# A top-k threshold search by two bits a round, with the weight split and the first expert product moved into attention

### Which function is being tuned?

```python
x = layernorm(x + attention(x))          # 16 heads of 8 on the first 128 channels, causal softmax
# first feed-forward: each of 16 experts takes its TOP = 2048 / 16 = 128 tokens; one shared expert_w
S = softmax(xf @ router_w + router_b)    # 2048 x 16
G, idx = top_k(S.T, 128)
out = xf[idx] @ expert_w + expert_b
x = layernorm(x + scatter_add(G * out))
x = layernorm(x + scan(sigmoid(gates), tanh(values)))   # gates, values = x @ W.T + b
# second feed-forward: rms norm, 8 experts of 128 (2 chosen per token) and one shared expert
x = layernorm(x + sum_e w_e * (silu(h @ w_gate[e]) * (h @ w_up[e])) @ w_down[e] + shared)
```

### What was edited?

The search takes two bits in each of 15 rounds: three thresholds are tried at once, the lower two counted on VectorE and the third on ScalarE by the sum of signs. The 30 bits are taken as 16 upper ones (as whole numbers), and then 14 lower ones as a fraction. The tables of steps are made on GpSimd at the start. The rounded part of the weights is made on ScalarE and the remainder on GpSimd during attention, three rows a step, from weights that are loaded one expert at a time into two buffers. The product with `expert_w` is made in slot 8 of each step of attention, through the two `misc` banks. The remainder of W1 moves from VectorE to GpSimd.

```diff
@@ constants
+Y_SLOT = 8
+SPLIT_SLOTS = (6, 7, 8)
+ROWS = 27
-BITS = 30
+BITS, LOW = 30, 14
+ROUNDS, FIRST_LOW = BITS // 2, (BITS - LOW) // 2
-MISC = 12
+MISC = 14
@@ attention: order of the uses of the two misc banks
-        NMT, QKV0, QKV1, FILL2, FILL3, XT, LG, OT0, OT1, FILL0, FILL1, INT = range(MISC)
+        NMT, QKV0, QKV1, FILL2, FILL3, XT, LG, OT0, OT1, Y0, Y1, FILL0, FILL1, INT = range(MISC)
@@ attention, sync: loads by expert, in place of six loads at the start
+            def expert_in(e):
+                if e >= 2:
+                    sp.wait_ge(wlo_ok, 3 * (e - 1))
...
+                sp.dma_start(w_in[:, e % 2, 0], gate.rearrange("(k p) f -> p k f", p=P)).then_inc(ld_e[e], 16)
...
             for b in range(NB):
                 sp.wait_ge(nmT_sb, b + 1)
...
+                expert_in(b + 1)
@@ attention, gpsimd, in each step (weights_low: a 128x256 subtraction; add_bias: a 128x512 addition)
+                for r in rows_of(s):
+                    weights_low(r)
...
+                if 0 <= s - 3 < NB:
+                    add_bias(s - 3)
@@ attention, scalar, in each step (weights_high: a rounding copy of 128x256)
+                    if k == Y_SLOT and has(Y0):
+                        for t in range(TT):
+                            y0_out(s - 3, t)
...
+                    if k in SPLIT_SLOTS:
+                        for r in rows_of(s)[SPLIT_SLOTS.index(k):SPLIT_SLOTS.index(k) + 1]:
+                            weights_high(r)
@@ attention, tensor
+            def y0_tile(b, t):
+                free_bank(b - ahead[Y0], Y0 + t)
...
+                for k in range(2):
+                    mm = pe.matmul(misc[(Y0 + t) % 2][:, 0:C], xT[:, b % 2, k, t * P:(t + 1) * P], m.e0w[:, k, :],
+                                   start=(k == 0), stop=(k == 1))
+                mm.then_inc(y0_ps, 1)
...
+                    if k == Y_SLOT and has(Y0):
+                        for t in range(TT):
+                            y0_tile(s - 3, t)
@@ rest_of_layers, scalar
+            def count(r):
+                act.wait_ge(cand_ok, r)
...
+                values = upper if r < FIRST_LOW else fine
+                    act.activation(junk[:, :], values[:, :], ACT.Sign, bias=thresholds(r)[:, 3:4],
+                                   accum_out=cnt[:, 2:3]).then_inc(counted_a, 1)
+            count(0)
...
             for k in range(2):
                 act.wait_ge(w1_ps, k + 1)
                 act.copy(w1T_hi[:, k, :].bitcast(F32R), mm[k][:, :]).then_inc(w1_sb, 1)
+                act.copy(w1T[:, k, :], mm[k][:, :]).then_inc(w1_sb, 1)
+                count(k + 1)
...
+            for r in range(3, ROUNDS):
+                count(r)
@@ rest_of_layers, vector
-            for r in range(BITS):
-                bit = 1 << (BITS - 1 - r)
...
-                dve.tensor_scalar(over[:, :, :].rearrange("p j t -> p (j t)"),
-                                  prob[:, :, :].rearrange("p j t -> p (j t)"), cand[:, :].bitcast(F32), None,
-                                  ALU.is_ge, ALU.add, accum_out=cnt[:, 0:1]).then_inc(counted, 1)
-                if r < 3 * (E1 + 1):
-                    dve.tensor_copy(row(w_hi, r).bitcast(F32R), row(m.w, r)).then_inc(whi_ok, 1)
...
-                v = tick(dve.tensor_scalar(flip[:, :], tr[1][:, r % 2:r % 2 + 1], float(TOP), float(bit), ALU.is_lt,
-                                           ALU.mult))
...
-                dve.scalar_tensor_tensor(cand[:, :], flip[:, :], bit >> 1, cand[:, :], ALU.bitwise_xor,
-                                         ALU.bitwise_xor).then_inc(cand_ok, 1)
+            for r in range(ROUNDS):
+                now, then = thresholds(r), thr[:, (r + 1) % 2, :]
...
+                for j in range(2):
+                    w = dve.tensor_scalar(above[:, j, :], values[:, :], now[:, 1 + j:2 + j], None, ALU.is_ge, ALU.add,
+                                          accum_out=cnt[:, j:j + 1])
+                w.then_inc(counted, 1)
...
+                v = tick(dve.scalar_tensor_tensor(pre[:, :], m.sign[:, :], now[:, 0:1], m.fans[:, r + 1, :], ALU.mult,
+                                                  ALU.add))
+                dve.wait_ge(totals, r + 1)
+                v = tick(dve.scalar_tensor_tensor(met[:, :], tr[1][:, 4 * (r % 2):4 * (r % 2) + 3], 1.0, need[:, :],
+                                                  ALU.mult, ALU.is_ge, accum_out=kth[:, :]))
+                dve.wait_ge(dve_c, v)
+                dve.scalar_tensor_tensor(then, m.step[:, r, :], kth[:, :], pre[:, :], ALU.mult, ALU.add
+                                         ).then_inc(cand_ok, 1)
@@ rest_of_layers, tensor
+                pe.wait_ge(counted_a, r + 1)
...
-                pe.matmul(tr[1][:, r % 2:r % 2 + 1], same, cnt[:, 0:1], start=True, stop=True).then_inc(totals, 1)
-                for k in range(2 * NT * r // BITS, 2 * NT * (r + 1) // BITS):
-                    y0_piece(k)
+                pe.matmul(tr[1][:, 4 * (r % 2):4 * (r % 2) + 3], same, cnt[:, :], start=True, stop=True
+                          ).then_inc(totals, 1)
```

More of the change, by code:

```diff
@@ L47 @@
 SOFTB_SLOT = 9
+Y_SLOT = 8
+SPLIT_SLOTS = (6, 7, 8)
+ROWS = 27
+N_LATER = 6
 FILL_SLOTS = (9, 10)
@@ L57 @@
 TOP = NB * T // E0
-BITS = 30
+BITS, LOW = 30, 14
+ROUNDS, FIRST_LOW = BITS // 2, (BITS - LOW) // 2
+N_TABLES = 6 + 2 * (ROUNDS + 1) + 4
 E1, TOP1 = 8, 2
@@ L79, in program @@
         m.x = keep("x", [P, NT, C])
-        m.xT = keep("xT", [P, 2, NB * T])
+        m.y0 = keep("y0", [P, NT, C])
         m.sg = keep("sg", [P, NT, E0])
@@ L86, in program @@
         m.ones = keep("ones", [P, P])
+        m.step = keep("step", [P, ROUNDS + 1, 4])
+        m.sign = keep("sign", [P, 4])
+        m.fan = keep("fan", [P, 4])
+        m.fans = keep("fans", [P, ROUNDS + 1, 4])
+        m.first = keep("first", [P, 2, 4])
         m.e0w = keep("e0w", [P, 2, C])
@@ L92, in program, with quantum, weight_row @@
         m.r1w = keep("r1w", [P, 2, E1])
-        with nc.sbuf_tensor("w", [P, 3, E1 + 1, 2, FF], F32) as m.w:
-            attention(nc, m, x_in, Wq, Wk, Wv, r0_w, r0_b, e0_w, e0_b, W1, b1, rms_w, r1_w, w_gate, w_up, w_down,
-                      sw_gate, sw_up, sw_down)
+        m.r1_hi = keep("r1_hi", [P, 2, E1])
+        m.r1_lo = keep("r1_lo", [P, 2, E1])
+        m.w_lo = keep("w_lo", [P, 3, E1 + 1, 2, FF])
+        m.w_hi = keep("w_hi", [P, 3, E1 + 1, 2, FF])
+        attention(nc, m, x_in, Wq, Wk, Wv, r0_w, r0_b, e0_w, e0_b, W1, b1, rms_w, r1_w, w_gate, w_up, w_down,
+                  sw_gate, sw_up, sw_down)
         rest_of_layers(nc, m, out)
+def quantum(r):
+    return 2.0 ** (BITS - LOW - 2 - 2 * r)
+def weight_row(weights, r):
+    return weights[:, r % 3, r // 3].rearrange("p k f -> p (k f)")
 class Kept:
@@ L128, in attention @@
         causal = sb("causal", [P, 4, P], BF16)
+        w_in = sb("w_in", [P, 2, 3, 2, FF])
         in_T = sb("in_T", [P, 2, T])
+        xT = sb("xT", [P, 2, 2, T])
         stacks = sb("stacks", [P, 2, 2, TT, NH, 64], BF16)
@@ L176, in attention @@
         ld_later, masks = sem("ld_later"), sem("masks")
+        ld_e = [sem(f"ld_e{e}") for e in range(E1 + 1)]
+        tables = sem("tables")
+        y0_ps, y0_sb, y0_ok = sem("y0_ps"), sem("y0_sb"), sem("y0_ok")
+        whi_ok, wlo_ok, r1_ok = sem("whi_ok"), sem("wlo_ok"), sem("r1_ok")
         def uses(s):
             return [0 <= s + ahead[n] < NB for n in range(MISC)]
-        NMT, QKV0, QKV1, FILL2, FILL3, XT, LG, OT0, OT1, FILL0, FILL1, INT = range(MISC)
-        ahead = {NMT: -1, QKV0: 1, QKV1: 1, FILL2: 0, FILL3: 0, XT: -3, LG: -3, OT0: -2, OT1: -2, FILL0: 1,
-                 FILL1: 1, INT: 2}
+        NMT, QKV0, QKV1, FILL2, FILL3, XT, LG, OT0, OT1, Y0, Y1, FILL0, FILL1, INT = range(MISC)
+        ahead = {NMT: -1, QKV0: 1, QKV1: 1, FILL2: 0, FILL3: 0, XT: -3, LG: -3, OT0: -2, OT1: -2, Y0: -3, Y1: -3,
+                 FILL0: 1, FILL1: 1, INT: 2}
         fills = [FILL0, FILL1, FILL2, FILL3]
@@ L190, in attention, with raw_row, rows_of @@
                    LG: (lg_in, 1, 1), FILL0: (q_sb, 8, 2), FILL1: (q_sb, 8, 4),
-                   FILL2: (q_sb, 8, 6), FILL3: (q_sb, 8, 8)}
+                   FILL2: (q_sb, 8, 6), FILL3: (q_sb, 8, 8), Y0: (y0_sb, 2, 1), Y1: (y0_sb, 2, 2)}
+        def raw_row(r):
+            return w_in[:, r // 3 % 2, r % 3].rearrange("p k f -> p (k f)")
+        def rows_of(s):
+            return range(max(3 * s - 3, 0), max(min(3 * s, ROWS), 0))
         def chunk(k):
@@ L219, in _ @@
                      (m.rms[:, :], rms_w.rearrange("(k p) -> p k", p=P)),
[L220 to L225, removed]
+                     (m.r1w[:, :, :], r1_w.rearrange("(k p) e -> p k e", p=P))]
             for dst, src in later:
                 sp.dma_start(dst, src, allow_slow_non_contiguous=True).then_inc(ld_later, 16)
+            def expert_in(e):
+                if e >= 2:
+                    sp.wait_ge(wlo_ok, 3 * (e - 1))
```

(183 more changed lines are left out.)

18 lines of the change are left out of this document (7 added, 11 removed).

### What does the profiler show before the change?

One profiled execution on the slowest core, in us unless ns is written; L12 is line 12 of the kernel. 1 busy time (PEld: TensorE's weight loads), 2 busy tenths in 40 slices (PEclk: granted clock), 3 DMA queues, 4 the chain that ended last, 5 costly groups with the idle time before them and its releaser, 6 DMA issues. The chain is left out here.

```text
span 514.7 us, 8334 instructions
## 1 busy us (share of the span) xinstructions
PE 406.4 (79%) x2849; PEld 310.6 (60%) x2863; DVE 397.2 (77%) x1197; ACT 192.6 (37%) x389; POOL 165.7 (32%) x234
## 2 busy tenths in 40 slices
PE   3656979888888665676753958699999999999992
PEld 1444656566666443333223746588888888888882
DVE  1588899999997432699987698778787878778775
ACT  2224756756766552100001526533222323323220
POOL 8000232332332431256521223113233433433332
PEclk9978999999999886556555988759899999999998
DMA  6900000000000000000000000000000100100101
GB/s 212 289 28 3 4 2 3 4 3 3 4 2 3 2 3 1 0 0 1 1 0 1 0 2 0 1 1 0 3 1 0 43 1 1 42 0 3 41 0 41
DMA packets 10472, 9.60 MB, mean 19 GB/s; under 512 B 1984, under 2 KB 9408, under 8 KB 10432
## 3 DMA queue, kind: packets, MB, share of 16 engines
q1 hardware_dynamic: 10432, 9.08, 5.9%
HBM read 6.79 MB, written 2.10 MB: 17 GB/s over the span
## 5 line engine op out<-in xcount | busy, mean ns | idle before, releaser
L952 POOL TENSOR_TENSOR act_lo<-act_in,act_hi 128x256 fp32r<-128x256 f32 x72 | 51.7, 739 | 101.7 <-PE dn L1330 56.0
L431 DVE TENSOR_REDUCE mx<-abank 128x2 f32<-128x512 f32 (+1 forms) x96 | 65.6, 687 | 5.8 <-PE abank L588 4.1
L282 POOL TENSOR_SCALAR_AFFINE_SELECT probs<-probs 128x1024 f32<-128x1024 f32 x32 | 35.3, 1103 | 105.0 <-ACT probs L349 105.0
L349 ACT ACTIVATE probs<-bbank 128x512 f32<-128x512 f32 x96 | 56.9, 604 | 24.6 <-PE bbank L602 24.5
L1330 PE MATMUL mm<-hT_hi,w_hi 128*128 128x512 f32 x144 | 58.9, 409 | 0.0
L1330 PE MATMUL mm<-hT_lo,w_hi 128*128 128x512 f32 x144 | 58.5, 406 | 0.0
L1330 PE MATMUL mm<-hT_hi,w_lo 128*128 128x512 f32 x144 | 58.2, 404 | 0.0
L1261 DVE SCALAR_TENSOR_TENSOR x<-dn,w,x 128x256 f32<-128x256 f32 x128 | 53.1, 477 | 1.3 <-PE dn L1330 0.9
L1242 DVE SCALAR_TENSOR_TENSOR half<-half,mm 128x512 f32<-128x512 f32 x36 | 24.7, 685 | 29.8 <-ACT half L1026 29.7
L588 PE MATMUL abank<-kT,qT 128*128 128x128 bf16 (+1 forms) x256 | 39.2, 258 | 7.6 <-DVE qT L487 4.9
L1330 PE MATMUL dn<-w_hi,act_hi 128*128 128x256 f32 x144 | 40.5, 281 | 0.9 <-POOL act_lo L952 0.9
(11 more groups left out here) (185 smaller groups left out, 925.5 us busy)
## 6 DMA issues: line engine op xcount, KB each, us to landing
x<-in_L_attn_x SPq DMA_DIRECT2D x8, 256.0 KB, 4.8
out<-x SPq DMA_DIRECT2D x8, 256.0 KB, 2.3
w<-in_L_ffn_w_down SPq DMA_DIRECT2D x1, 1024.0 KB, 10.2
w_nat<-in_L_attn_W SPq DMA_DIRECT2D x1, 512.0 KB, 5.7
e0w<-in_L_ffn_expert_w SPq DMA_DIRECT2D x1, 256.0 KB, 5.1
qT<-nmT SPq DMA_DIRECT2D x16, 12.0 KB
e0b<-in_L_ffn_expert_b SPq DMA_DIRECT2D x1, 128.0 KB, 5.7
w<-in_L_ffn_sw_gate SPq DMA_DIRECT2D x1, 128.0 KB, 3.8
```

The source lines that it names most:

```text
L282: pool.affine_select(out=part, in_=part, compare_op=ALU.is_ge, fill=0.0, base=0, pattern=[[0, 8], [1, P]], channel_multiplier=-1).then_inc ...
L349: act.activation(probs[:, u, k % 6, :], bbank[n % 3][:, :], ACT.Exp, scale=SCALE).then_inc(b_exp, 1)
L431: dve.tensor_reduce(mx[:, t, par, pairs[0]:pairs[-1] + 1], abank[n % 2][:, :].rearrange("p (h s) -> p h s", h=len(pairs)), AX.X, ALU.max). ...
L952: pool.tensor_tensor(act_lo[:, i % 2, at].bitcast(F32R), act_in[:, i % 2, at], act_hi[:, i % 2, at], ALU.subtract).then_inc(lo_ok, 1)
```

### What were the times without the change?

| what | value |
|---|---|
| time, median of 2 runs | 516.34 us (515.92 to 516.76) |
| the profiled execution | 516.41 us, span 514.7 us |
| PE busy | 406.4 us (79%) |
| DVE busy | 397.2 us (77%) |
| ACT busy | 192.6 us (37%) |
| POOL busy | 165.7 us (32%) |

### Faster or slower?

New time over old: 1.0248, so slower.

| | before | after |
|---|---|---|
| time, median | 513.19 us (512.39 to 516.76, 10 runs) | 526.83 us (525.09 to 528.4, 11 runs) |
| ratio | | 1.0248, 95% interval 1.022 to 1.0277 |
| span of the profiled execution | 514.7 us | 523.9 us |
| start of the transposes that open the search | 208.39 us | 245.13 us |
| first addition of the experts' sum to x | 269.48 us | 277.38 us |

The change made the kernel slower by 2.5%. Three numbers tell where: attention ends 36.7 us later, the search with its head and tail takes 32.3 us where it took 61.1, and what follows is the same within 1.3 us. These stretches are those of the two profiled executions, which are 9.2 us apart; the medians are 13.6 us apart.

What follows compares the result with a forecast made beforehand. The prediction took two stretches to matter: the search, one serial loop of thirty rounds, and attention, where VectorE hardly rests. Its sum was 516.3 - 26 - 2 + 2 + 14 = 504 us, range 494 to 514.

Steps and rivals of the forecast that it cites:

- 0.2 us a step for GpSimd's splits: In attention: the weight splitting moved to GpSimd was priced at 0.2 us in each step.
- the discount for the last steps: In attention's last steps: the added cost was to be less, because VectorE has slack there.
- Fifteen rounds of 1.65 us: In the search: 1.13 + 0.40 + 0.12 = 1.65 us a round, 24.8 us in all, saving 26 us.
- 2 us saved around the loop: Around the search: the W1 split leaves VectorE and the last limit arithmetic loses its neighbour, 2 us saved.
- 2 us lost to two copies of W1: In the search's rounds one and two: two W1 copies hold up ScalarE's counts, 2 us lost.
- The second tile of the product waits for the division: In attention: TensorE issues the next score chunk only after this tile; 2 us in each of eight steps, 16 us.
- 14 us in the sum for attention: In attention: total cost of the moved work, about 14 to 18 us back, entered as 14 in the sum.
- The sentence on the other side: In attention: two-bank ring and added ScalarE and GpSimd work stretch eight steps by 5 us, 530 us; slower had chance 0.09.

### Why was the prediction wrong?

The prediction was 504 us, 494 to 514, faster; the kernel went from 513.2 to 526.8 us. The main cause, shown by the runs: the work that the change moves into attention lengthens it by 36.7 us (the search starts at 245.1 us where it started at 208.4), more than the 27.5 us that the search and all behind it gain (306.3 us to 278.8). With the product with `expert_w` and 24 of the 27 remainders of the weights left out together, the kernel took 491.5 us, 4.6% less than before.

Two steps of the prediction failed, both in the price of attention: the 0.2 us a step for GpSimd's splits, and the discount for the last steps. Point by point:

- *Fifteen rounds of 1.65 us, 24.8 us in all, 26 us saved.* Right: 1.64 us in an undisturbed round, 25.9 us in all, 25.2 us saved. The last round of the search before, which had no weight splitting beside it, was the right row to build on.
- *2 us saved around the loop, 2 us lost to two copies of W1 ahead of ScalarE's counts.* Both were small: the head and tail of the search gained 3.6 us, and one round took 2.24 us where the others take 1.64. All in all the search gained 28.8 us where 26 were forecast, so the error does not lie here.
- *The second tile of the product waits for the division, and the next maximum waits for TensorE: 2 us a step.* Right as a mechanism and in size: 1.77 us of waiting in slot 9 of a full step, in which the product takes 2.2 us where 2.3 were forecast.
- *0.2 us a step for GpSimd's splits.* This is the term that failed first. VectorE negates the maxima of the scores and splits them in three parts by a chain of five 128x32 operations, and TensorE waits for its end. In a full step this chain grew from 1.07 to 3.03 us, because GpSimd's three subtractions (2.08 us) and the bias (1.26 us) stand just there; with both left out it took 1.07 us again. So a full step grew by 4.2 us, 19.7 to 23.9, and not by 2.2: 1.8 by the wait for TensorE, 2.0 by the chain, and some 0.5 us that were not traced. By the last copy of negated maxima attention was 25.0 us late. The prediction had read the same thing in the search before, a 128x1 update of 0.16 us that took 0.67 in the mean beside GpSimd's subtractions, and had credited its end as a gain, without charging the same work at its new place.
- *Less in the last steps, where VectorE has slack.* This failed too. The three steps in which no scores are left to make grew from 35.7 to 47.4 us. There most of the work is one chain from engine to engine, and slack of VectorE is no room for work on TensorE, ScalarE and GpSimd that stands in that chain. The product of a step takes up to 3.8 us where it takes 2.2 in a full step, waits included, at a granted clock of TensorE of 0.61 to 0.63 in the last 25 us of attention; it was 0.63 in the last 12 us before the change too. GpSimd makes remainders and bias ahead of the scales of the norm: in one of these steps the scales' input was ready at 214.84 us, and they began at 217.46. One guess brought no gain: with the exponential of the softmax put ahead of the product's copies on ScalarE the time was 530.5 us, at a somewhat lower granted clock.
- *14 us in the sum for attention, 14 to 18 by the working.* Measured: 36.7 us, 25.0 of it up to the last copy and 11.7 in the last steps. The sentence on the other side, 5 us in each of eight steps and 530 us, came nearest, and was given as the unlikely case.

How the loss divides was measured by leaving work out, in shares of the time before: the product costs 5.9% where the remainders are made in attention and 4.1% where they are not; the remainders 3.0% and 1.2%; 1.5% goes with the bias alone. ScalarE's rounding copies and the loads by expert are not the cause: with these and three of the 27 remainders left, a full step is 20.0 us against 19.7, and the search starts 3.7 us late and not 36.7. And for the product the place is the cause, not the work: with it put back into the search of two bits a round, all else as changed, the kernel takes 506.2 us, 2.0% faster than before, and the product costs 7 us there and not 30.

Of the 11.7 us of the last steps 8.8 go when the product with its bias is left out, 5.1 with the bias alone, 3.7 with the remainders and 11.2 with product and remainders. How they divide between TensorE's clock and GpSimd's order was not isolated.

The Trainium skill, page "SBUF — State Buffer", section "Who interferes with whom", says that a VectorE instruction with two inputs in SBUF, the on-chip memory, contends with a GpSimd instruction that reads SBUF, that copy, cast and tensor_scalar can under conditions on their operands, and that tensor_reduce on trn2 never does. The traces here agree on the first two: 0.19 us became 0.66 (two inputs), 0.18 became 1.17 (cast) and 0.69 (tensor_scalar). The tensor_reduce kept 0.69, but it reads TensorE's output bank here, so no run shows that rule for a reduction from SBUF.

### What carries over to other kernels?

Work that is moved off a serial stretch has to be priced at its new place, operation by operation: what does it stand in front of in each engine's order, and which small operations of VectorE's critical chain run while GpSimd works on SBUF. An engine's idle time in a stage that is one chain is not room: the product cost 30 us in attention. In a stage where the engine is free beside the chain, as TensorE in the shortened search, most of it is: the same product cost 7 us there. When two parts of a change are moved together, leave out each and both, since costs that meet in one queue need not add: here 4.1% and 1.2% became 7.0%.

### What did the runs show of the hardware?

In the search before, TensorE's granted clock was 0.50 to 0.59, near its lower level of 1.2 GHz, in each 10 us, with the product in all 30 rounds and 7.0 to 7.3 us of busy time in 10. With the product put into twelve shorter rounds, it was 0.50 while TensorE was busy for all of 228 to 232 us, after that 0.88 to 1.00, at or near the higher level of 2.4 GHz, and 0.70 in another stretch in which it was busy throughout. Columns are the stretch in us, its length, busy time of PE, PEld (weight loads), DVE, ACT and POOL, then PEclk, DMA share and GB/s.

```profile
228.00:232.00 4.00, 4.00 (x11) 2.80 (x11) 2.17 (x14) 1.20 (x4) 0.56 (x1) 0.50 0.00 0
232.00:236.00 4.00, 3.47 (x15) 2.38 (x14) 3.69 (x17) 1.79 (x5) 1.97 (x2) 0.90 0.00 0
236.00:240.00 4.00, 2.49 (x12) 1.53 (x11) 3.75 (x14) 2.02 (x6) 1.27 (x1) 1.00 0.00 0
240.00:244.00 4.00, 2.73 (x11) 2.05 (x12) 3.58 (x17) 1.33 (x5) 1.26 (x1) 0.88 0.01 2
244.00:248.00 4.00, 4.00 (x15) 2.83 (x13) 2.92 (x15) 2.02 (x5) 1.43 (x2) 0.70 0.00 0
```

The same 64 matmul halves took 21.0 us of TensorE there and 36.7 us in the search before. By the timelines both the grouping and the clock have a part in it: at a granted clock of 0.50 two halves in a row took 1.20 us before the change (0.60 each) and six in a row 2.91 us with the product back in the search (0.49 each), and at 1.00 six in a row took 1.54 us (0.26 each). That the denser packing is what raised the clock is not shown.

VectorE's small operations show GpSimd's work beside them in their own length: a 128x32 cast of 0.18 us was recorded with 1.17 us, to the end of GpSimd's addition, and so looks like a slow operation and not like a wait.
